# Graph network kernel: first nodes of a step by one register load, scatter tiles shared anew, and part of each tail's normalisation on ScalarE

### What does this kernel compute?

```python
x += L0(h)   # y = segment_sum((h @ W)[src] * edge_weight) + bias; layernorm(y) * gamma + beta
x += L1(h)   # twice: tanh(segment_sum((h @ W)[src] * norm) + b), layernorm, * g + be
x += L2(h)   # gated edge MLP with edge_attr_32, segment_sum, node MLP; layernorm(h + update) * g + be
x += L3(h)   # segment_sum(gelu(h @ W_pre + b)[src] * edge_attr_96), node MLP
```

### What does the change do?

The first nodes of all sets are also kept as separate integers in `step_i`, and a step of `block_pass` loads its ten by one call. In `normalize` the first ten tiles stay two VectorE operations each; of the other 15, ScalarE computes `(src - mean) * rstd` in one activation each, and VectorE multiplies by the gain and adds the offset in two operations over all 15. The stages' shares of the scatter are now 186, 23, 58, 21, 58, 34 and 420 tiles (counting stage, `l0_tail`, pass, `l1_middle`, pass, `l1_tail_all`, `mlp_pass`), where they were 186, 29, 58, 30, 58, 37 and 402.

```diff
+        step_i = sb("step_i", [1, STEPS, STEP + -STEP % 4], I32)
...
-        def normalize(dve, link, src, gain, offset, to, offset_ready=None):
-            for c in range(C):
+        OWN_TILES = 10
+        def normalize(dve, link, src, gain, offset, to, centre_ready, centred, offset_ready=None):
+            nc.vector.tensor_tensor(shift[:], neg_mean[:], rstd[:], ALU.mult).then_inc(centre_ready, 1)
+            for c in range(OWN_TILES):
                 last = nc.vector.scalar_tensor_tensor(out=t[:, c, :], in0=src[:, c, :], scalar=neg_mean[:, c:c + 1],
                                                       in1=gain[:], op0=ALU.add, op1=ALU.mult)
             link(last)
             if offset_ready is not None:
                 dve.wait_ge(offset_ready, 1)
-            for c in range(C):
+            for c in range(OWN_TILES):
                 last = nc.vector.scalar_tensor_tensor(out=to[:, c, :], in0=t[:, c, :], scalar=rstd[:, c:c + 1],
-                                                      in1=offset(c), op0=ALU.mult, op1=ALU.add)
-            link(last)
+                                                      in1=offset(slice(c, c + 1))[:, 0], op0=ALU.mult, op1=ALU.add)
+            rest = slice(OWN_TILES, C)
+            dve.wait_ge(centred, 1)
+            link(nc.vector.tensor_tensor(t[:, rest, :], t[:, rest, :],
+                                         gain[:].unsqueeze(1).to_broadcast([PN, C - OWN_TILES, F]), ALU.mult))
+            link(nc.vector.tensor_tensor(to[:, rest, :], t[:, rest, :], offset(rest), ALU.add))
+
+        def centre_act(act, src, centre_ready, centred):
+            act.wait_ge(centre_ready, 1)
+            for c in range(OWN_TILES, C):
+                last = nc.scalar.activation(t[:, c, :], src[:, c, :], ACT.Identity, bias=shift[:, c:c + 1],
+                                            scale=rstd[:, c:c + 1])
+            last.then_inc(centred, 1)
...
+        def step_nodes(i):
+            return nc.values_load_multi_w_load_instructions(step_i[0:1, i, 0:STEP], engines=[mybir.EngineType.DVE],
+                                                            min_val=0, max_val=N)[1]
...
+            nc.vector.tensor_copy(step_i[:, :, 0:STEP], t_base[0:1, :].rearrange("p (i k) -> p i k", k=STEP))
...
-                            firsts = [n for m in range(STEP // 2) for n in set_nodes(dve, i * STEP // 2 + m)]
+                            firsts = step_nodes(i)
...
+                        centre_act(act, t, centre_ready, centred)      # in each of the four tails, after the first root
...
-        UNTIL = (186, 215, 273, 303, 361, 398)
+        UNTIL = (186, 209, 267, 288, 346, 380)
```

More of the change, by code:

```diff
@@ L1461, in l0_tail @@
             with signals("s_proj", "s_steps", "s_var", "s_std", "s_h", "s_turned", "s_deg", "s_sdeg",
-                         "s_wturn", "s_wtaken", "s_wprod", "s_beta", "s_scale", "s_stored") as S:
+                         "s_wturn", "s_wtaken", "s_wprod", "s_beta", "s_scale", "s_stored", "s_centre", "s_centred") as S:
                 (projected, steps, var_ready, std_ready, h_ready, turn_done, deg_ready, sdeg, w_turned,
-                 w_taken, w_product, beta_ready, scale_ready, stored) = S
+                 w_taken, w_product, beta_ready, scale_ready, stored, centre_ready, centred) = S
                 with nc.Block() as block:
@@ L1510, in _ @@
                         link(nc.vector.reciprocal(dis[:], std_deg[:]))
-                        normalize(dve, link, t, L0_gamma, lambda c: x_beta[:, c, :], x, beta_ready)
+                        normalize(dve, link, t, L0_gamma, lambda tiles: x_beta[:, tiles, :], x, centre_ready, centred,
+                                  beta_ready)
                         statistics(dve, link, lambda c: x[:, c, :], var_ready, std_ready, 1)
@@ L1536, in l1_tail @@
         def l1_tail(dve, link, k, projected, var_ready, std_ready, z_ready, tanh_done, gain, offset, to,
-                    offset_ready=None):
+                    centre_ready, centred, offset_ready=None):
             for b in range(BANKS):
@@ L1547, in l1_tail @@
                        lambda b: dve.wait_ge(tanh_done, b + 1))
-            normalize(dve, link, h, gain, offset, to, offset_ready)
+            normalize(dve, link, h, gain, offset, to, centre_ready, centred, offset_ready)
         def l1_middle(step_blocks, first_tile, end_tile, scatter):
-            with signals("s_proj", "s_steps", "s_var", "s_std", "s_h", "s_turned", "s_z", "s_tanh", "s_stored") as S:
-                projected, steps, var_ready, std_ready, h_ready, turn_done, z_ready, tanh_done, stored = S
+            with signals("s_proj", "s_steps", "s_var", "s_std", "s_h", "s_turned", "s_z", "s_tanh", "s_stored",
+                         "s_centre", "s_centred") as S:
+                (projected, steps, var_ready, std_ready, h_ready, turn_done, z_ready, tanh_done, stored, centre_ready,
+                 centred) = S
                 with nc.Block() as block:
@@ L1564, in _ @@
                         root(act, var_ready, std_ready, 0)
+                        centre_act(act, h, centre_ready, centred)
                         take_turned(act, aggT, turn_done)
@@ L1570, in _ @@
                         l1_tail(dve, link, 0, projected, var_ready, std_ready, z_ready, tanh_done, L1_g_scaled,
-                                lambda c: L1_be_scaled[:], t)
+                                lambda tiles: L1_be_scaled[:].unsqueeze(1).to_broadcast(
+                                    [PN, tiles.stop - tiles.start, F]), t, centre_ready, centred)
                         nc.vector.tensor_tensor(h[:], t[:], per_node(dis), ALU.mult).then_inc(h_ready, 1)
@@ L1620, in l1_tail_all @@
             with signals("s_proj", "s_steps", "s_var", "s_std", "s_h", "s_turned", "s_z", "s_tanh", "s_feat", "s_pre",
-                         "s_even", "s_odd", "s_beta", "s_scale", "s_stored", "s_ones") as S:
+                         "s_even", "s_odd", "s_beta", "s_scale", "s_stored", "s_ones", "s_centre", "s_centred") as S:
                 (projected, steps, var_ready, std_ready, h_ready, turn_done, z_ready, tanh_done, feat_ready, pre_done,
-                 even_taken, odd_taken, beta_ready, scale_ready, stored, ones_ready) = S
+                 even_taken, odd_taken, beta_ready, scale_ready, stored, ones_ready, centre_ready, centred) = S
                 with nc.Block() as block:
@@ L1673, in _ @@
                         l1_tail(dve, link, 1, projected, var_ready, std_ready, z_ready, tanh_done, L1_g[1],
-                                lambda c: x_beta[:, c, :], x, beta_ready)
+                                lambda tiles: x_beta[:, tiles, :], x, centre_ready, centred, beta_ready)
                         statistics(dve, link, lambda c: x[:, c, :], var_ready, std_ready, 1)
@@ L1702, in l2_tail @@
             with signals("s_hid", "s_hidt", "s_proj", "s_steps", "s_var", "s_std", "s_h", "s_turned",
-                         "s_feat", "s_pre", "s_gelu", "s_tab", "s_beta", "s_scale", "s_stored", "s_ones") as S:
+                         "s_feat", "s_pre", "s_gelu", "s_tab", "s_beta", "s_scale", "s_stored", "s_ones", "s_centre",
+                         "s_centred") as S:
                 (hid_done, hid_taken, projected, steps, var_ready, std_ready, h_ready, turn_done,
-                 feat_ready, pre_done, gelu_done, table_ready, beta_ready, scale_ready, stored, ones_ready) = S
+                 feat_ready, pre_done, gelu_done, table_ready, beta_ready, scale_ready, stored, ones_ready, centre_ready,
+                 centred) = S
                 with nc.Block() as block:
@@ L1728, in _ @@
                         root(act, var_ready, std_ready, 0)
+                        centre_act(act, t, centre_ready, centred)
                         root(act, var_ready, std_ready, 1)
@@ L1746, in _ @@
                         statistics(dve, link, lambda c: t[:, c, :], var_ready, std_ready, 0, summed_bank)
-                        normalize(dve, link, t, L2_g, lambda c: x_beta[:, c, :], x, beta_ready)
+                        normalize(dve, link, t, L2_g, lambda tiles: x_beta[:, tiles, :], x, centre_ready, centred,
+                                  beta_ready)
                         statistics(dve, link, lambda c: x[:, c, :], var_ready, std_ready, 1)
```

### Where does the old version spend its time?

How to read it: one execution, slowest core, us unless ns; L and a number is a source line. 1 busy time by engine, 2 the same in 40 slices (tenths; PEclk the granted TensorE clock), 3 DMA queues, 4 the chain that set the end, 5 groups by cost and what they waited for, 6 DMA issues and landing times. The chain is left out here.

```text
span 2051.8 us, 50956 instructions
## 1 busy us (share of the span) xinstructions
PE 1722.7 (84%) x18502; PEld 1561.2 (76%) x18502; DVE 1535.5 (75%) x3770; ACT 810.7 (40%) x1703; POOL 1065.2 (52%) x997
## 2 busy tenths in 40 slices
PE   1699999999739629724999999999999549999996
PEld 0588888888639529723888888888888349999995
DVE  7988889797553353371888888888888549999992
ACT  0677777777220010022566656666555120000001
POOL 3218888888577277367777777777740200000000
PEclk9899999999769859956999999999999659999995
DMA  2757787777539348415999898999973029999980
GB/s 69 272 231 263 287 294 277 282 289 280 209 102 384 131 181 333 186 45 171 286 289 293 283 282 294 282 281 288 295 229 115 0 93 370 388 372 383 378 308 27
DMA packets 154635, 503.72 MB, mean 245 GB/s; under 512 B 32531, under 2 KB 32531, under 8 KB 142986
## 3 DMA queue, kind: packets, MB, share of 16 engines
q1 hardware_dynamic: 114084, 329.77, 47.2%
q0 software_dynamic: 32368, 106.55, 14.8%
q10 hardware_dynamic: 7920, 64.00, 8.0%
HBM read 341.59 MB, written 158.62 MB: 244 GB/s over the span
## 5 line engine op out<-in xcount | busy, mean ns | idle before, releaser
L1049 POOL DMA_INDIRECT slots<-row_stage,rows_i x800 | 957.3, 1197 | 284.1 <-issue 225.9
L2021 ACT ACTIVATE m_both<-ps,unpower 128x1536 f32<-128x1536 f32 x147 | 226.6, 1541 | 52.8 <-PE ps L1952 52.8
L1285 PE MATMUL ps<-hot_cd,hot_src 125*128 125x300 f16 (+2 forms) x800 | 222.2, 278 | 19.3 <-DVE hot_low L1147 19.0
L1965 PE MATMUL ps<-t,m_both 128*97 128x80 f32 x2350 | 234.8, 253 | 2.3 <-DVE t L2076 2.3
L2167 PE MATMUL ps<-p_hot,p_msg 128*96 128x80 f32 x2350 | 228.5, 250 | 4.5 <-DVE p_msg L2204 4.5
L1965 PEld LDWEIGHTS ps<-t,m_both 128*97 128x97 f32 x2350 | 213.2, 166 | 11.8 <-DVE t L2076 2.4
L1289 PE MATMUL ps<-hot_cd,hot_low 125*128 125x300 f16 (+2 forms) x800 | 221.7, 277 | 0.0
L1287 PE MATMUL ps<-hot_cd,hot_high 125*128 125x300 f16 (+2 forms) x800 | 221.7, 277 | 0.0
L1952 PE MATMUL ps<-store,m_sel 125*128 125x192 f16 x2350 | 220.7, 247 | 0.0
L2167 PEld LDWEIGHTS ps<-p_hot,p_msg 128*96 128x96 f32 x2350 | 212.0, 165 | 6.0 <-issue 3.7
L1952 PEld LDWEIGHTS ps<-store,m_sel 125*128 125x128 f16 x2350 | 187.4, 98 | 33.4 <-issue 33.3
(11 more groups left out here) (271 smaller groups left out, 2748.4 us busy)
## 6 DMA issues: line engine op xcount, KB each, us to landing
slots<-clear SPq DMA_DIRECT2D x147, 520.0 KB, 5.1
pairs<-slots SPq DMA_DIRECT2D x108, 520.0 KB, 6.3
row_stage<-in_edge_rows POOLq DMA_DIRECT2D x46, 1105.0 KB
m_rows<-slots SPq DMA_DIRECT2D x93, 520.0 KB
p_rows<-slots SPq DMA_DIRECT2D x93, 520.0 KB, 6.3
m_src<-src_rows SPq DMA_DIRECT2D x147, 256.0 KB
p_src<-src_rows SPq DMA_DIRECT2D x147, 256.0 KB
step_blocks<-blocks ACTq DMA_DIRECT2D x30, 1250.0 KB, 8.8
```

Of the source, the lines that this page charges most:

```text
L1049: pool.indirect_dma_start(slots, bass.IndirectOffsetOnAxis(ap=rows_i[:, j:j + 1], axis=0), row_stage[s % 2][:, k, :], None).then_inc(scatt ...
L1285: pe.matmul(window(bank), hot_src[r][:, k, :], cells, start=(k == COVER[0]), stop=(k == COVER[-1]))
L1965: mm = pe.matmul(ps[0:F1, SCATTER_BANK + s % 2, 0:WIN_PART], both[i % 3][:, k, 0, :], hot[i % 3][:, k, :], start=(c == 0), stop=(c == C - 1))
L2021: nc.scalar.activation(both[i % 3][:].rearrange("p (q g) b f -> p q (g b) f", g=2)[:, :, :, 0:F], ps[:, 0:Q, 0:4 * F].rearrange("p q (g f) ...
```

### How fast was the old version?

| | before |
|---|---|
| time, median of 3 (us) | 2052.1 (2049.31 to 2052.39) |
| profiled execution: own time / span (us) | 2053.44 / 2051.8 |
| TensorE matmul busy | 1722.7 us, 84% |
| VectorE busy | 1535.5 us, 75% |
| ScalarE busy | 810.7 us, 40% |
| GpSimd busy | 1065.2 us, 52% |
| mean granted TensorE clock | 0.909 of full speed |

### What was expected?

VectorE's issue was taken to bound the two aggregation passes and GpSimd's scatters the tails. Passes 34 us, tails 27 us, less 4 us for late rows, made 57 us off: 1995 us, range 1978 to 2018 us.

### Did it help?

Faster: a run takes 1.7% less time than it did.

| | before | after |
|---|---|---|
| time, median (us) | 2051.97 (4 runs, 2049.31 to 2052.39) | 2015.97 (4 runs, 2014.12 to 2017.87) |
| ratio, with 95% interval | | 0.9827 (0.981 to 0.9844) |
| profiled execution: own time / span (us) | 2053.44 / 2051.8 | 2014.12 / 2011.2 |
| TensorE matmul busy | 1722.7 us, 84% | 1718.8 us, 85% |
| VectorE busy | 1535.5 us, 75% | 1507.8 us, 75% |

What follows compares the result with a forecast made beforehand.

Steps and rivals of the forecast that it cites:

- The aggregation passes: Two passes: one load cuts VectorE's 3.17 us issue per step, TensorE then sets the pace; 34 us less in both.
- the term of under 2.5 us for the one load: Aggregation step: loading ten values by one call brings VectorE's issue from 3.17 us to below 2.5 us.
- The tails: Stretches around the passes: 18 fewer scatter tiles at 1.27 us give 22.9 us, with shorter compute 25 to 30 us.
- The compute's own saving: Normalisation in each tail: 11.7 us becomes 9.1 us, 2.6 us less, counting directly only in the last tail.
- The mis-sized term: First three tails: normalisation 2.6 us shorter, enough for the compute to stay near GpSimd's new end.
- The message pass: It takes the 18 tiles, about 23 us more scattering, in its reserve, with up to 4 us lost to late rows.
- The stated way to a slower kernel: Aggregation step: one call becomes ten loads of 0.63 us, step 8.3 us, time about 2145 us; slower given 0.03.

### Why the time fell by 36 us and not by 57

The main cause of the gain is that 18 tiles of the scatter left the three tails (the stretches before, between and behind the two aggregation passes) in which GpSimd's scatters had ended last: with the old shares put back alone the kernel took 2043.5 us for 2016.0 us. The main cause of its size, less than forecast, is that the new register load did not make VectorE's step shorter: the step took 5.28 us for 5.11 us, and the passes lost 3.2 us where 34 us had been forecast.

**The aggregation passes: this step failed.** The prediction held that VectorE, at 5.11 us a step, paced the passes, that one load for five would bring it under TensorE's step of 4.5 us, and that the two passes would give 34 us. The first part was right, the second wrong: the passes grew by 1.3 and 1.9 us. The prediction had put the 3.17 us of issue down to the number of loads. What was wrong is the term of under 2.5 us for the one load. In the traces each loaded value brings a range check of two instructions, 0.275 us together: five in a step before, since a packed value was checked as one, and ten after. And a load of ten values takes 1.06 us where one of a single value takes 0.30 us. So 1.7 us of loads and 1.4 us of checks became 1.1 and 2.75 us. The issue grew to 3.89 us, the additions shrank from 1.94 to 1.38 us because the unpacking went, and the step ended at 5.28 us. With the ten values' checks left out of the changed kernel the step fell to TensorE's pace of 4.34 us, the passes from 111.4 and 112.2 to 90.8 and 91.3 us, and the time from 2016.0 to 1972.9 us. With five unchecked packed loads it was 1977.1 us, so the number of loads hardly matters while VectorE's step stays under TensorE's. With ten further, lighter checks (0.13 us each) a step's issue grew by 1.35 us and the time to 2066.7 us (one run). The 34 us were there and a little more, 38 us against the passes before; with its checks the load could not fetch them. The prediction did say that no row priced this load, but it gave a time under 2.5 us all the same; VectorE's instructions of one step before would have shown that ten of the fifteen in front of the additions were checks, 1.4 of the 3.17 us, and that their number goes by the values checked.

**The tails: right that the scatters ended them, too small in size.** The prediction took 22.9 us for 18 tiles fewer at 1.27 us, 2.6 us for the last tail, and 25 to 30 us in all. The first three tails lost 39.0 us (13.4 + 16.4 + 9.2) and the last 3.6 us. The compute's own saving was forecast well: 11.7 us became 9.1 us, with fifteen activations in 5.48 us and two wide operations of 1.66 us. The mis-sized term is the shorter normalisation in the first three tails: the prediction counted it there only as what lets the compute keep up with GpSimd, at nothing of its own. With the normalisation put back alone these tails were 3.0, 2.8 and 5.1 us longer, 10.9 us in sum. The other 28.1 of the 39.0 us are the shares, for 22.9 us: 2.7 us of the difference is a shorter delay between the last scatter and the next stage (5.36, 3.33 and 3.93 us became 3.27, 3.05 and 3.62 us, the cause is open), the rest is staging transfers that left the tails and somewhat shorter scatters.

The normalisation acts in two ways. Where the compute ends a tail, its own 2.6 us count, as in the first two after the change. Where GpSimd ends it, GpSimd's scatters become shorter: with the old shares and the new normalisation the first three tails were 3.9, 3.9 and 5.2 us shorter than before, and GpSimd's last scatter ended as much sooner, with the same number of tiles. A scatter takes 0.97 us when VectorE leaves it alone, but up to 4.74 us beside VectorE's sweeps; in the second tail the excess fell from 11.1 to 4.4 us with the shorter normalisation. The Trainium skill says in SBUF — State Buffer, "SBUF: two separate sides", that VectorE and GpSimd share one pair of ports, which one of them holds for a whole instruction while the other is blocked; an operation of VectorE with two inputs in SBUF is named as one that takes it, against an instruction of GpSimd that reads SBUF. The trace agrees in part: in the tails the long scatters (over 1.3 us) stand only where VectorE sweeps or runs its wide operations, but a single operation of a sweep lasts 0.23 us, and one scatter within a sweep took 0.98 us. That the port is the reason, no run here isolates.

**What each part brought.** With the old shares put back alone the kernel took 2043.5 us, with the normalisation put back alone 2029.4 us, with the five packed loads put back alone 2011.8 us. The shares are thus worth about 27.5 us (22.9 us by the profiled executions; the runs with the old shares spread over 12.5 us), the centring on ScalarE about 13.5 us, and the load costs about 4 us: 27.5 + 13.5 - 4 = 37, near the measured 36 us. So the parts nearly add up, and neither needs the other for its gain. The worth of the load rests on the pass times, which differ by 3.7 us in sum; the medians' intervals overlap.

**The message pass: right.** Up to 4 us were expected to be lost to the 18 tiles moved there; the pass took 2.8 us longer, and GpSimd's last scatter came 60 us before its end.

**The stated way to a slower kernel did not come.** It was ten loads of 0.63 us each. There was one load, of 1.06 us, but the ten values brought their price in their checks.

### What carries over to other kernels?

Before pricing a register load, read the engine's instruction stream: count what stands beside it (range checks, unpacking) and ask whether that, and the load itself, grows with the loads or with the values. Fewer loads of more checked values can be the dearer form; where values are in range by construction, leaving the checks out was worth 43 us here. Where two engines end a stage within a few microseconds of each other, look whether the instructions of one stretch those of the other: a shorter piece of work on the engine that is not last can still end the stage sooner, by 12.9 us in three tails here with the old shares.

### What was not expected of the hardware?

A scatter by GpSimd of 0.97 us took 4.74 us beside VectorE's operations on two SBUF inputs. VectorE was held up as well: in the third tail one addition of VectorE over 125x480 took 5.12 us beside GpSimd's addition of 5.33 us, and 0.66 us without it, in both kernels. The two rows are of the kernel before:

```profile
881.24 5.33 POOL L1448 TENSOR_TENSOR x_beta<-x,L_gnn_be 125x2400 f32<-125x2400 f32 x1
...
881.98 5.12 DVE L1544 TENSOR_TENSOR t<-t,L_gnn_b 125x480 f32<-125x480 f32 x1
```

Waits of TensorE can cost twice, but did not always. In the first pass of the kernel with ten more checks, where TensorE idled up to 2.5 us before a step, five groups of 50 matmuls took 6.15 us for 4.51 us, at a granted clock of 0.72 to 0.76 in two stretches around them (the levels are 1.2 and 2.4 GHz, so the clock was at the lower one for part of each). In its second pass, with idle times of up to 2.7 us, every separate group took 4.51 us at a clock of 1.00 from 808 us on; what decides between the two, no run here shows. With no waits, in the kernel without checks, the clock was 1.00 from 610 us on and a step took 4.34 us.
